# Ring loads held and issued together, and the value and output products one group later, in a fused cross-attention block

## What was changed

In the three plans, the value products V go from hooks 20 and 21 to 21 and 22, the output products O from 22 to 23. On VectorE the splits R come one hook later and G 3 moves behind the next stage's first GELU splits; the next chunk's A 0 and A 1 stand ahead of N 2 and N 3. On ScalarE, in even stages, the ring loads 0, 1 and 2 are no longer issued as their buffers come free but together with 3 and 4, behind the third part.

```diff
--- before.py
+++ after.py
@@ -62,17 +62,17 @@
 PE_PLAN = {
     2: [("Q", 0), ("Q", 1), ("Q", 2), ("Q", 3)],
     4: [("S", 0)], 6: [("S", 1)], 8: [("S", 2)], 10: [("S", 3)],
-    20: [("V", 0), ("V", 1)], 21: [("V", 2), ("V", 3)],
-    22: [("O", 0), ("O", 1), ("O", 2), ("O", 3)],
+    21: [("V", 0), ("V", 1)], 22: [("V", 2), ("V", 3)],
+    23: [("O", 0), ("O", 1), ("O", 2), ("O", 3)],
 }
 
 ACT_PLAN = {
     2: [("Q", 0), ("Q", 1), ("Q", 2), ("Q", 3)],
     9: [("E", 0), ("E", 1)], 11: [("E", 2)], 12: [("E", 3)], 13: [("Z", 0), ("Z", 1)],
     14: [("Z", 2)], 16: [("Z", 3)],
-    20: [("V", 0), ("V", 1)], 21: [("V", 2), ("V", 3)],
-    23: [("R", 0)], 24: [("R", 1)], 26: [("M", 0), ("M", 1)],
-    29: [("A", 0), ("A", 1)], 31: [("A", 2), ("A", 3)],
+    21: [("V", 0), ("V", 1)], 22: [("V", 2), ("V", 3)],
+    24: [("R", 0)], 25: [("R", 1)], 26: [("M", 0), ("M", 1)],
+    28: [("A", 0), ("A", 1)], 30: [("A", 2), ("A", 3)],
 }
 
 DVE_PLAN = {
@@ -80,11 +80,10 @@
     4: [("S", 0)], 6: [("S", 1)], 8: [("S", 2)], 10: [("U", 0), ("U", 1), ("S", 3)],
     12: [("U", 2)], 13: [("U", 3)], 14: [("L", 0), ("L", 1)],
     16: [("L", 2), ("L", 3)],
-    20: [("V", 0), ("V", 1)], 21: [("V", 2), ("V", 3)],
-    22: [("O", 0), ("O", 1), ("G", 0), ("O", 2), ("G", 1), ("O", 3), ("G", 2), ("G", 3)],
-    23: [("R", 0)], 24: [("R", 1)],
-    25: [("N", 0), ("N", 1)], 27: [("M", 0), ("M", 1)], 28: [("N", 2), ("N", 3)],
-    29: [("A", 0), ("A", 1)], 30: [("A", 2), ("A", 3)],
+    21: [("V", 0), ("V", 1)], 22: [("V", 2), ("V", 3)],
+    23: [("O", 0), ("O", 1), ("G", 0), ("O", 2), ("G", 1), ("O", 3), ("G", 2)],
+    24: [("G", 3), ("R", 0)], 25: [("R", 1), ("N", 0), ("N", 1)], 27: [("M", 0), ("M", 1)],
+    28: [("A", 0), ("A", 1), ("N", 2), ("N", 3)], 30: [("A", 2), ("A", 3)],
 }
 
 PLAN_FIRST = {
@@ -978,7 +977,8 @@
                             act.wait_ge(w1_stored, 16 * (d + 2))
                         wait(act, c22_set, st)
                         part(0, parts[0])
-                        reload(0)
+                        if d % 2:
+                            reload(0)
                     hook(HOOKS * d)
                     if before:
                         act.wait_ge(c12_set, st)
@@ -988,12 +988,15 @@
                     hook(HOOKS * d + 1)
                     if ff:
                         part(1, parts[1])
-                        reload(1, 2)
+                        if d % 2:
+                            reload(1, 2)
                     hook(HOOKS * d + 2)
                     hook(HOOKS * d + 3)
                     if ff:
                         act.wait_ge(c11_set, st + 1)
                         part(2, parts[0])
+                        if d % 2 == 0:
+                            reload(0, 1, 2)
                         reload(3, 4)
                     hook(HOOKS * d + 4)
                     hook(HOOKS * d + 5)
```

## What the kernel has to compute

```python
q = layer_norm(query, ln1_g, ln1_b)
qh, kh, vh = heads(q @ wq + bq), heads(context @ wk + bk), heads(context @ wv + bv)
scores = where(pos_in_block <= arange(Sq), qh @ kh.T * hd ** -0.5, -inf)
o = softmax(scores) @ vh
x = query + o @ wo + bo
h = layer_norm(x, ln2_g, ln2_b)
out = x + gelu(h @ w1 + b1) @ w2 + b2          # w1: 512 x 2048, w2: 2048 x 512
```

## The kernel as it stood

| | |
|---|---|
| time, median of 3 | 2058.93 us (2058.73 to 2066.78) |
| profiled execution, its own time | 2065.01 us |
| span in the profile | 2063.1 us |
| TensorE busy | 1789.3 us (87%) |
| VectorE busy | 1282.2 us (62%) |
| ScalarE busy | 952.3 us (46%) |
| GpSimd busy | 688.6 us (33%) |
| mean granted TensorE clock | 0.937 of full |
| ring loads (w_ring<-w_sums from ScalarE) | 441 of 256 KB, median 3.2 us from issue to landing |
| chain that ended last | PE 59%, DVE 12%, SyncE's queue 9%, DMA 8% |

### Its profile

How to read it: one execution, slowest core, us unless ns; L and a number is a source line. 1 busy time by engine, 2 the same in 40 slices (tenths; PEclk the granted TensorE clock), 3 DMA queues, 4 the chain that set the end, 5 groups by cost and what they waited for, 6 DMA issues and landing times.

```text
span 2063.1 us, 33019 instructions
## 1 busy us (share of the span) xinstructions
PE 1789.3 (87%) x12501; PEld 1059.9 (51%) x12501; DVE 1282.2 (62%) x1838; ACT 952.3 (46%) x1341; POOL 688.6 (33%) x592
## 2 busy tenths in 40 slices
PE   6535589898999989798998999899897988989899
PEld 3222346455555645455564555556554655646465
DVE  6756676555676656566676556666675656766632
ACT  5724645435354534445453444545443453535443
POOL 2656334231433324133342324233341314333200
PEclk9767899999999999999999999999998999999999
DMA  7454454555655355556635545564536556453441
GB/s 260 105 143 140 128 145 111 120 115 128 133 139 123 95 130 129 101 128 143 129 92 134 122 118 118 133 138 120 125 104 119 118 127 133 116 128 105 107 138 62
DMA packets 407954, 258.21 MB, mean 125 GB/s; under 512 B 323417, under 2 KB 324993, under 8 KB 407297
## 3 DMA queue, kind: packets, MB, share of 16 engines
q1 hardware_dynamic: 344304, 140.57, 31.8%
q10 hardware_dynamic: 63504, 115.63, 19.2%
HBM read 151.80 MB, written 24.12 MB: 85 GB/s over the span
## 4 chain that ended last, share of the span: by engine, by line
PE 59%; DVE 12%; SPq 9%; DMA 8%; issue 4%; POOL 3%; ACT 3%; DVEq 1%; ACTq 0%; POOLq 0%
PE ff_ps L1689 21%; PE ff_ps L1667 17%; PE at_ps L1436 16%; SPq L512 8%; DMA arena<-norm_hl 5%; PE at_ps L1591 2%; DMA act_T<-norm_hl 2%; PE at_ps L1611 2%; DVE arena L1072 2%; DVE qT L1072 1%; DMA w_sums<-arena 1%; DVEq L1043 1%; DVE stats L1042 1%; POOL rstd L623 1%; DVE arena L1336 1%
## 5 line engine op out<-in xcount | busy, mean ns | idle before, releaser
L1689 PE MATMUL ff_ps<-w_all,arena 128*128 128x512 f16 x3072 | 753.0, 392 | 44.3 <-DVE arena L1072 44.3
L1667 PE MATMUL ff_ps<-arena,w_ring 128*128 128x256 f16 x5376 | 645.1, 277 | 50.4 <-ACT arena L967 22.5
L1667 PEld LDWEIGHTS ff_ps<-arena,w_ring 128*128 128x128 f16 x5376 | 534.0, 99 | 177.2 <-issue 42.4
L1689 PEld LDWEIGHTS ff_ps<-w_all,arena 128*128 128x128 f16 x3072 | 298.7, 100 | 389.0 <-issue 54.0
L967 ACT ACTIVATE arena<-ff_ps 128x512 f32<-128x512 f32 x256 | 151.4, 591 | 493.3 <-PE ff_ps L1667 466.6
L623 POOL TENSOR_TENSOR rstd<-ve,minus_half 128x1 f32<-128x1 f32 x128 | 89.4, 699 | 742.3 <-DVE ve L1047 742.3
L1072 DVE SCALAR_TENSOR_TENSOR arena<-arena,scales 128x512 f16<-128x512 f32 x260 | 227.7, 886 | 35.7 <-ACT arena L973 17.4
L970 ACT ACTIVATE arena<-arena,b1p,scales 128x512 f32<-128x512 f32 x256 | 205.6, 803 | 1.8
L973 ACT ACTIVATE arena<-arena,scales 128x512 f16<-128x512 f32 x256 | 184.8, 722 | 8.4
L702 POOL TENSOR_TENSOR arena<-arena,rsum 128x1024 f32<-128x1024 f32 x64 | 122.2, 1930 | 164.2 <-DVE rsum L1347 164.2
L1436 PE MATMUL at_ps<-act_T,wq_hi 128*128 128x512 f16 x496 | 154.6, 395 | 25.7 <-DMA act_T<-norm_hl 25.7
(11 more groups left out here) (180 smaller groups left out, 2033.8 us busy)
## 6 DMA issues: line engine op xcount, KB each, us to landing
w_ring<-w_sums ACTq DMA_DIRECT2D x441, 256.0 KB, 3.2
x_sb<-in_x SPq DMA_DIRECT2D x64, 256.0 KB, 2.7
out_x<-arena SPq DMA_DIRECT2D x64, 256.0 KB, 3.6
w_sums<-arena SPq DMA_DIRECT2D x4, 1792.0 KB, 7.4
w_all<-in_L_xattn_w SPq DMA_DIRECT2D x4, 1024.0 KB, 13.6
arena<-in_L_xattn_w SPq DMA_DIRECT2D x3, 1024.0 KB, 6.8
arena<-in_L_xattn_w SPq DMA_DIRECT2D x12, 256.0 KB, 5.5
w_ring<-w_sums SPq DMA_DIRECT2D x7, 256.0 KB, 4.3
```

The costliest lines, as they stand in the source:

```text
L1667: last = nc.tensor.matmul(out_ap, w1_ring[:, i, k, s, cols_of], left(1 - par, i, m, k), start=(n == 0 and q == 0 and i in (0, 1, 3)), stop ...
L1689: last = nc.tensor.matmul(ff2_ps[:, t, :], g_pair[j][:, s, at:at + P], m[:, row], start=(begin and i == 0), stop=(end and i == 2))
```

## Expected

TensorE was taken to bound the kernel, busy 1789 of 2063 us, so gains could come only through its waits and clock. Terms 30 + 6 + 15 - 15 - 5 gave 31 us faster, 2028 us; predicted 2029 us, range 2002 to 2058.

## Timing with the edit

The kernel now needs 4.0% less time.

| | before | after |
|---|---|---|
| time, median of 3 | 2058.93 us (2058.73 to 2066.78) | 1982.91 us (1967.35 to 1986.26) |
| ratio, 95% interval | | 0.960 (0.951 to 0.969) |
| span in the profile | 2063.1 us | 1981.0 us |
| TensorE busy | 1789.3 us | 1761.8 us |
| mean granted TensorE clock | 0.937 | 0.960 |

The account below looks back on a forecast made before the run.

Parts of the forecast that it names:

- the held ring loads: ScalarE's ring loads in even stages: holding them clears the first transposes but crowds the last; counted as nothing.
- beside the last one: At the last transpose: five loads leave where two did, set against the cleared first transposes; net counted as nothing.
- The clock: TensorE's clock behind the value products' wait: up to 1.6 us more a chunk possible, 0.4 counted, 6 us gained.
- Moving the value products behind nine down products: Wait ahead of the value products: nine down products moved into it hide about 2 us a chunk, 30 us gained.
- the plans' terms: Whole kernel: 30 + 6 + 15 - 15 - 5, a gain of 31 us, with the held loads at nothing.
- The query products: Wait ahead of the next query product: twelve down products lost as cover, normalisation started earlier; 5 us lost.
- The output products' wait for the value halves: ScalarE reaches the second pair of value evictions later, so output products may wait about 1 us, 15 us lost.
- The GELU splits ahead of VectorE's other steps: TensorE's wait for VectorE's splits: own-half splits of normalised rows go behind the GELU splits, 1 us a chunk, 15 us gained.
- The strongest way to the other side: Last transpose and next query product each about 2 us later: 60 us against 31, giving 2088 us; slower given 0.15.

## Looking back

### Why the prediction was wrong

The direction was right, the size was not: 31 us were summed, 76 were measured, and the time of 1983 us lies below the range of 2002 to 2058 us.

**The main cause of the outcome is the held ring loads, for which the prediction counted nothing.** With the loads held and every other step as before, the kernel took 1978.2 us against 2061.8, a ratio of 0.963, where the whole change has 0.960. Stage 2, where the probabilities are transposed, carries it: held in that stage alone the loads gave a ratio of 0.959, in stage 0 alone 0.992. The mechanism is shared DMA engines. They are in full use (a share of 0.97 to 1.09 of the 16 engines) from the first probability transpose to the landing of the last, so what the ring loads add to that stretch delays the landing. In the slot at 1095 us of the kernel before 3.95 MB move in it, and 3.14 MB in the slot at 1053 us with the loads held, the difference being three loads of 256 KB; the landing came 2.6 us sooner. Averaged over the 14 slots behind the first two the stretch from the first transpose's issue to the value products fell from 18.5 to 14.4 us with the loads held, and 14 times 4.05 us (the unrounded difference) is 57 us of the 59 by which the wait fell. With loads of 1 KB issued by ScalarE in the places of the held ones the kernel still took 1982.6 us, so it is the traffic and not the issue. Bytes alone do not give the length of the stretch: before, it ran from 15.8 to 22.3 us over 14 slots with the same bytes, and why is open. The Trainium skill says in DMA: Bandwidth & Descriptors, section Queues, rings and completion order, that each DMA engine "round-robins between the queue rows it has work for"; the trace agrees so far, as 2.10 MB of transposes from SyncE's queue and 1.84 MB of loads from ScalarE's move side by side in the stretch of the slot at 1095 us; the order of the turns was not read.

**The failing step** is the one that counted the held loads at nothing: the five loads leaving together, "beside the last one", were taken to cancel what the first transposes gain. They did not. Over 14 slots the last transpose was issued on average 11.7 us behind the first in the kernel before and 9.0 us with the whole change, since the issues ahead of it got shorter. It landed 6.6 us behind its own issue before and 5.7 us after, so the five loads beside it did not make it slower. Two loads were in that late place before as well, so three loads went from ahead of the third transpose to behind the issue of the last (in the slot at 1057 us after the change, the five leave from 1052.4 us on and the last transpose's issue begins at 1050.5). The trace of before already pointed at it: ring loads between the issues of the four transposes, issues of 1.8 to 3.7 us each in the slot at 1095 us, and pairs of 9.2 and 10.8 us in the worst slot.

**The clock was counted at 6 us and gave 27.5.** The prediction let most of the wait stand and so kept the low clock behind it. The value products' wait went from 6.3 us each to 16.4 us in all; behind a wait of 3.0 us the nine down products took 2.12 us, at the full clock, behind one of 5.7 us they took 3.72, at a granted clock of 0.55. The length of the wait does not decide it alone: over the 5 us behind a wait of 1.87 us (at 938 us, with the loads alone held) the granted clock was 0.66. With the loads alone held, busy time fell by 28.4 us, so the clock too is the loads' doing: with the new plans and the loads issued as before it fell by 2.7 us.

**Moving the value products behind nine down products** was counted at 30 us. The term itself held: with the new plans and the loads issued as before, that wait fell from 94.9 to 66.9 us, 28 us. But so changed the kernel was 1.5% slower (ratio 1.015, interval 1.009 to 1.020), so the sum of the plans' terms, forecast as a gain of 31 us, was wrong in sign. The missed terms are these. Product 6, the last combined product of a stage, waits 24.7 us for VectorE's sum at the end of a longer queue in stage 3, which the prediction did not see. The query products wait 16 us more, where 5 was counted. The output products' wait for the value halves was counted at 15 us and measured 11.

**The GELU splits ahead of VectorE's other steps** were counted as a gain of 15 us and gave 6.7. With the loads held and the products late, but VectorE's steps in their old order, that wait is 82.2 us and the kernel takes 2006.2 us, against 47.4 us and 1978.2 us with the products in their old place too. So with the loads held, the later value and output products by themselves cost 28 us, and the new order repairs most of what they break.

**The strongest way to the other side** was 2088 us: the last transpose about 2 us later for the five loads beside it, and the next query product 2 us later for the output chain. The first did not happen, as that transpose landed 5.7 us behind its issue against 6.6. The second happened with the new plans and the loads issued as before (25.7 to 41.9 us); with the whole change it is gone (23.2 us).

The change as a whole is not told apart from the held loads alone: ratios 0.960 (0.951 to 0.969) and 0.963 (0.958 to 0.968). In the traces the plans take 20 us more from the value products' wait and 10 us from the GELU splits', and give back 24 on product 6, 11 on the output products and 8 on the query products. The wait of product 6 comes from the new order of the steps, as it is gone with the old one; the wait of the output products comes from the later place, as it is 13.9 us there too. Not tried: the new order with the products in their old place, and the later value products with the output products left where they were.

### What to carry to other kernels

Where a wait ends on a DMA, look at the DMA engines' share in the stretch between its issue and its landing, not over the span (about half here over the span, full in the stretch). If they are full, count the bytes that other queues put there: here three loads of 256 KB with slack, issued behind the critical transfers, gave about 4 us a slot, and the clock behind the shortened wait was worth half as much again (28 us beside 59). A move of work that fills one wait also moves every chain behind it: run it without its companions before giving it credit.

### What the runs showed of the hardware

Issuing a transposing DMA of the probabilities kept SyncE's queue for a median of 3.4 us in the kernel before. For the second pair the median is 3.4 us before and 2.3 us after the change; it is 3.4 us with the loads held in stage 0 alone and 2.4 us with small loads in the places of the held ones. So this issue time is not a constant: it is longer while the bytes of another queue's loads are under way, and it ran from 1.5 us to 6.5 us for the same shape over the traces before and after. That a queue's own issue is slowed in this way was not expected.

Five ring loads issued during the last transpose, where two were before, did not make it slower: it landed 5.7 us behind its issue on average, against 6.6 us before.
